# Expert layers: slots inverted by one-hot products, rows gathered and results scattered by each tile

**Profiler page.** One profiled execution on the slowest core, in us unless ns is written; L12 is line 12 of the kernel. 1 busy time (PEld: TensorE's weight loads), 2 busy tenths in 40 slices (PEclk: granted clock), 3 DMA queues, 4 the chain that ended last, 5 costly groups with the idle time before them and its releaser, 6 DMA issues. The chain is left out here.

```text
span 2556.7 us, 35142 instructions
## 1 busy us (share of the span) xinstructions
PE 2035.0 (80%) x12684; PEld 1408.9 (55%) x12684; DVE 1682.9 (66%) x2593; ACT 982.2 (38%) x1605; POOL 1014.8 (40%) x663
## 2 busy tenths in 40 slices
PE   7888829885999924878899789979899972599990
PEld 4555618782344413645566456646566642489990
DVE  5677664544979994788788878897788862122224
ACT  3333100001222201656675476656666740133330
POOL 2122242303425541264576456554566643200005
PEclk9999959997999957989999899999999986799995
DMA  3101036214000002000000000000000002521113
GB/s 140 35 27 65 1 129 226 79 34 130 0 1 0 1 0 85 1 1 1 27 1 1 1 27 1 1 1 1 1 1 1 1 1 89 210 102 38 34 34 103
DMA packets 50816, 104.25 MB, mean 41 GB/s; under 512 B 6084, under 2 KB 39384, under 8 KB 46040
## 3 DMA queue, kind: packets, MB, share of 16 engines
q1 hardware_dynamic: 40440, 52.68, 6.3%
q0 software_dynamic: 10208, 49.33, 5.3%
HBM read 76.80 MB, written 25.17 MB: 40 GB/s over the span
## 5 line engine op out<-in xcount | busy, mean ns | idle before, releaser
L1793 POOL TENSOR_TENSOR x_total<-x_total,x_pt 128x1024 f32<-128x1024 f32 x186 | 439.3, 2362 | 198.0 <-ACT x_pt L1852 182.1
L1873 ACT ACTIVATE x_pt<-PS,x_maskf 128x512 f32<-128x512 f32 x544 | 332.3, 687 | 181.7 <-PE PS L2141 181.2
L1955 DVE TENSOR_TENSOR PS<-x_pt,PS 128x512 f32<-128x512 f32 x480 | 333.2, 694 | 74.3 <-ACT x_pt L1873 37.3
L2112 PE MATMUL PS<-x_pt,x_vs 128*64 128x256 f32 x2176 | 288.2, 406 | 77.6 <-ACT x_pt L1852 72.4
L1973 DVE TENSOR_TENSOR x_pt<-x_pt,PS 128x1024 f32<-128x1024 f32 x320 | 320.2, 1049 | 0.7 <-PE PS L2159 0.7
L1852 ACT ACTIVATE x_pt<-x_pt 128x1536 f32<-128x1536 f32 (+1 forms) x160 | 266.1, 1664 | 50.1 <-DVE x_pt L1973 49.8
L2141 PE MATMUL PS<-x_qs,x_ks 64*128 64x256 f32 x2176 | 281.7, 395 | 1.5 <-ACT x_pt L1873 1.5
L2112 PEld LDWEIGHTS PS<-x_pt,x_vs 128*64 128x64 f32 x2176 | 154.3, 144 | 206.6 <-ACT x_pt L1852 78.3
L1127 DVE COPY m_own<-f_w 128x2048 f32 x62 | 85.9, 1386 | 245.3 <-PE PS L1057 171.9
L1057 PEld LDWEIGHTS PS<-m_xT,m_own 128*128 128x128 f32 x1984 | 235.6, 195 | 9.2 <-DVE m_own L1127 5.1
L1057 PE MATMUL PS<-m_xT,m_own 128*128 128x128 f32 x1984 | 236.8, 279 | 4.6 <-DVE m_own L1127 4.1
(11 more groups left out here) (258 smaller groups left out, 2916.6 us busy)
## 6 DMA issues: line engine op xcount, KB each, us to landing
f_w<-in_L_ffn_w POOLq DMA_DIRECT2D x32, 1024.0 KB, 7.0
m_xin<-xs SPq DMA_DIRECT2D x62, 128.0 KB, 2.2
ys<-m_y SPq DMA_DIRECT2D x62, 128.0 KB, 1.7
a_ctxT<-in_ctxT SPq DMA_DIRECT2D x8, 800.5 KB, 4.5
x_cx<-in_ctx SPq DMA_DIRECT2D x4, 1536.0 KB
xs<-zeros SPq DMA_DIRECT2D x1, 5248.0 KB, 19.6
xs<-zeros SPq DMA_DIRECT2D x1, 3200.0 KB, 14.1
l_w<-in_L_attn_w POOLq DMA_DIRECT2D x6, 512.0 KB, 6.4
```

Of the source, the lines that this page charges most:

```text
L1793: ins = nc.gpsimd.tensor_tensor(total2[:], first, tile[:, 2 * k + 2:2 * k + 4, :], ALU.add)
L1873: nc.scalar.activation(pt[:, s % 2, t, :].rearrange("p (h n) -> p h n", h=2), PS[:, first:first + 2, half], ACT.Identity, bias=maskf[:, b ...
L1955: ins = nc.vector.tensor_tensor(acc, tile, acc, ALU.max)
L2112: mm = nc.tensor.matmul(PS[h * HDX:(h + 1) * HDX, AVB, 0:QN], vs[:, p % 2, t, h * HDX:(h + 1) * HDX], pt[:, u % 2, t, h * QN:(h + 1) * QN] ...
```

**Timings so far.**

| what | before |
|---|---|
| time, median of 3 runs | 2559.51 us |
| the profiled execution's own time | 2558.26 us |
| its span | 2556.7 us |
| TensorE busy (matmul) | 2035.0 us, 80% |
| VectorE busy | 1682.9 us, 66% |
| ScalarE busy | 982.2 us, 38% |
| GpSimd busy | 1014.8 us, 40% |
| mean granted TensorE clock, share of full speed | 0.906 |
| first transposes of the experts' products, layer 0 and 1 | 373.63 and 2195.04 us |
| first gather of the collection, layer 0 and 1 | 571.77 and 2499.95 us |

**Reference program.**

```python
def _L0_ffn_ref(x, Wr, br, ln_g, ln_b, W1, b1, W2, b2):
    router_probs = jax.nn.softmax(xt @ Wr + br, axis=-1)
    gates = jnp.max(router_probs, axis=-1, keepdims=True)
    idx = jnp.argmax(router_probs, axis=-1)
    xn = (xt - mu) * jax.lax.rsqrt(var + LN_EPS) * ln_g + ln_b
    h = jax.nn.relu(onehot-selected xn @ W1[idx] + b1[idx])
    y = (h @ W2[idx] + b2[idx]) * gates

def _L1_ffn_ref(x, gate_w, w1, b1, w2, b2):
    gate_scores = jax.nn.softmax(xf @ gate_w, axis=-1)
    topk_scores, topk_idx = jax.lax.top_k(gate_scores, 2)
    topk_scores = topk_scores / jnp.sum(topk_scores, axis=-1, keepdims=True)
    h = jax.nn.gelu(xf @ w1[e] + b1[e]); y = h @ w2[e] + b2[e]
    out = sum over the two experts of topk_scores * y
x = _layernorm(x + experts(x))
```

**Patch.** The dispatch finds, by equality tests on VectorE and accumulating products on TensorE, which token (or which spare row) sits in each slot. The rows are kept in token order in DRAM: layer 0 writes them normalized (without scale and shift) during the first attention, layer 1 during the cross-attention. Each tile of the products gathers its rows with one indirect DMA and scatters its results with another, straight to token order, both issued by GpSimd; expert weights are loaded from SyncE's queue instead of GpSimd's. In layer 0 ScalarE applies scale and shift with the copy of the transposed tile. The collection loads the results with one plain DMA per group of four tiles and choice, and ScalarE applies its normalization. The bias of the next attention is split in 128 partitions in small steps between the tiles, and the clearing of the list in DRAM goes. `XR` and `YR` are the numbers of buffers for gathered rows and for results in the two layers.

```diff
+XR = (3, 4)
+YR = (2, 3)
...
+            def store_rows(end):
+
+                for t in range(kept[0], end):
+                    sp.wait_ge(xn_ready, t + 1)
+                    sp.dma_start(g["xr0"][(t + 1) % T * P:((t + 1) % T + 1) * P, :], xn[:, t % XN, :]).then_inc(xn_stored[t % XN], 16)
+                kept[0] = max(kept[0], end)
+
...
                         sp.dma_start(xT[:, (b + 1) % 2], g["xT"][b + 1]).then_inc(xT_loaded[(b + 1) % 2], 16)
-            g["clear"](sp, 0)
...
                         .then_inc(x1pb_ready, 1)
+                if tile(g_ - 4):
...
+            def third_statistics(t):
+                dve.wait_ge(x2_ready, t + 1)
+                if t >= 2:
+                    dve.wait_ge(xn_ready, t - 1)
+                statistics(2, t, X[:, t, :], mv3_ready)
+
+            def third_norm(t):
+                dve.wait_ge(rs3_ready, t + 1)
+                if t >= XN:
+                    dve.wait_ge(xn_stored[t % XN], 16 * (t // XN))
+                at = 4 + t % 2
+                nc.vector.tensor_scalar(xn[:, t % XN, :], X[:, t, :], mv[:, at, 0:1], rs[:, at:at + 1],
+                                        ALU.subtract, ALU.mult).then_inc(xn_ready, 1)
 
...
+                        if tile(g_ - 4):
+                            third_norm(g_ - 4)
...
+                        if tile(g_ - 3):
+                            third_statistics(g_ - 3)
...
+        def gather(pool, i):
+
+            pool.indirect_dma_start(out=xin[:, i % XR[layer], :], out_offset=None, in_=g["xr%d" % layer][:, :],
+                                    in_offset=bass.IndirectOffsetOnAxis(ap=source[:, i:i + 1].bitcast(U32), axis=0))\
+                .then_inc(xin_loaded[i % XR[layer]], 16)
...
-            for t in range(T):
-                if layer == 0:
-                    pool.wait_ge(xn_ready, t + 1)
-                for c in range(C):
-                    n = t * C + c
-                    pool.indirect_dma_start(out=xs[:, :], out_offset=bass.IndirectOffsetOnAxis(ap=slot[:, n:n + 1].bitcast(U32), axis=0),
-                                            in_=rows[:, t, :], in_offset=None).then_inc(scattered, 16)
-            pool.wait_ge(scattered, 16 * TC)
...
+            if layer == 1:
+                pool.wait_ge(g["xr1_stored"], g["xr1_stores"])
+            pool.wait_ge(index_ready, 2)
+            for i in range(XR[layer] - 1):
+                gather(pool, i)
...
+            act.wait_ge(more_consts, 6)
+            act.wait_ge(in_tile_ready, 1)
+            nc.scalar.activation(names[:, :, 1, :], in_tile[:], ACT.Copy, scale=token[:]).then_inc(tokens_named, 1)
...
+            link(nc.vector.tensor_tensor_scan(flat(cum), flat(again), PS[:, COUNTS, 0:(N + 1) * E], 0.0, ALU.mult, ALU.add))
+            link(nc.vector.tensor_tensor(more[:], cum[:, :, N:N + 1].to_broadcast([P, E, T]),
+                                         limits[:, None, :].to_broadcast([P, E, T]), ALU.is_gt))
+            link(nc.vector.reduce_sum(ntile[:, 1:E + 1], more[:], AX_X))
+            link(nc.vector.tensor_tensor_scan(tend[:], ones[:, 0:E + 1], ntile[:], 0.0, ALU.mult, ALU.add))
+            link(nc.vector.scalar_tensor_tensor(base[:], tend[:, 0:E, None].to_broadcast([P, E, N]), float(P), cum[:, :, 0:N],
+                                                ALU.mult, ALU.add))
+            dve.wait_ge(ranked, 1)
+            link(nc.vector.tensor_tensor(at[:], PS[:, RANKS, 0:N * E].rearrange("p (e n) -> p e n", e=E), base[:], ALU.add))
+            link(nc.vector.tensor_tensor(at[:], at[:], by_expert[:, :, 1:], ALU.mult))
+            link(nc.vector.reduce_sum(slotf[:], at[:].rearrange("p e n -> p n e"), AX_X))
+            link(nc.vector.tensor_copy(slot[:], slotf[:]))
+            link(nc.vector.tensor_scalar(tile_of[:], slot[:], 7, None, ALU.logical_shift_right))
+            link(nc.vector.tensor_scalar(place_of[:], slot[:], P - 1, None, ALU.bitwise_and))
+            dve.wait_ge(more_consts, 6)
+            nc.vector.tensor_tensor(in_tile[:], tile_of[:, :, None].to_broadcast([P, N, NT]),
+                                    iota[:, None, 0:NT].to_broadcast([P, N, NT]), ALU.is_equal).then_inc(in_tile_ready, 1)
+            for q in range(PARTS):
+                part = slice(q * NP, (q + 1) * NP)
+                nc.vector.tensor_tensor(here[:, part, :], place_of[:, part, None].to_broadcast([P, NP, P]),
+                                        places[:, None, :].to_broadcast([P, NP, P]), ALU.is_equal).then_inc(here_ready, 1)
+                if q == 0:
+                    dve.wait_ge(in_tile_ready, 1)
+                    nc.vector.tensor_tensor(names[:, :, 0, :], in_tile[:], number[:, :, None].to_broadcast([P, N, NT]), ALU.mult)\
+                        .then_inc(tiles_named, 1)
+            link(nc.vector.tensor_tensor(past[:], iotaf[:, :, None].to_broadcast([P, NT + 2, E]),
+                                         tend[:, None, 1:E + 1].to_broadcast([P, NT + 2, E]), ALU.is_ge))
+            link(nc.vector.reduce_sum(tef[:], past[:], AX_X))
+            link(nc.vector.tensor_scalar(tef[:], tef[:], float(E - 1), None, ALU.min))
+            link(nc.vector.tensor_copy(tile_expert[:], tef[:]))
+
+            dve.wait_ge(all_placed, 1)
+            link(nc.vector.tensor_scalar(placed[:], PS[:, PLACED, 0:NT], float(P), None, ALU.mult))
+            link(nc.vector.tensor_tensor(placed[:], placed[:], PS[:, PLACED, NT:2 * NT], ALU.add))
+            link(nc.vector.scalar_tensor_tensor(unused[:], placed[:], 0.0, spare[:], ALU.is_equal, ALU.mult))
+            nc.vector.tensor_tensor(target[:], placed[:], unused[:], ALU.add).then_inc(index_ready, 1)
+            dve.wait_ge(index_ready, 1)
+            nc.vector.tensor_scalar(source[:], target[:], ROWS - 1, None, ALU.bitwise_and).then_inc(index_ready, 1)
...
+            nc.tensor.matmul(PS[:, RANKS, 0:N * E], before[:], by_expert[:, :, 1:], start=True, stop=True).then_inc(ranked, 1)
+            pe.wait_ge(tokens_named, 1)
+            pe.wait_ge(tiles_named, 1)
+            for q in range(PARTS):
+                pe.wait_ge(here_ready, q + 1)
+                for m in range(q * NP, (q + 1) * NP):
+                    mm = nc.tensor.matmul(PS[:, PLACED, 0:2 * NT], here[:, m, :],
+                                          names[:, m].rearrange("p i j -> p (i j)"), start=(m == 0), stop=(m == N - 1))
+            mm.then_inc(all_placed, 1)
...
-            load_x(0)
-            load_x(1)
-            for i in range(NT + 1):
-                if i + 2 < NT:
-                    load_x(i + 2)
-                if i >= 1:
-                    sp.wait_ge(y_ready, i)
-                    sp.dma_start(rows(ys, i - 1), y[:, (i - 1) % 2, :]).then_inc(y_stored[(i - 1) % 2], 16)
-            for q in range(2):
-                sp.wait_ge(y_stored[q], 16 * ((NT + 1 - q) // 2))
+            for e in range(EARLY, E):
+                load_expert(sp, e)
+            sp.wait_ge(w_loaded, 32 * E)
+            if layer == 0:
+                g["l1_load"](sp)
...
         def _(pool):
-            for e in range(EARLY, E):
-                load_expert(pool, e)
-            pool.wait_ge(w_loaded, 32 * E)
-            if layer == 0:
-                g["l1_prepare"](pool, prepared)
+            def scatter(i):
+                pool.wait_ge(y_ready, i + 1)
+                pool.indirect_dma_start(out=ys[:, :], out_offset=bass.IndirectOffsetOnAxis(ap=target[:, i:i + 1].bitcast(U32), axis=0),
+                                        in_=y[:, i % YN, :], in_offset=None).then_inc(y_stored[i % YN], 16)
+
+            for i in range(NT + 1):
+                if i + XN - 1 < NT:
+                    if i >= 1:
+                        pool.wait_ge(xT_done, i)
+                    gather(pool, i + XN - 1)
+                if i >= 1:
+                    scatter(i - 1)
+                if layer == 0:
+                    g["l1_prepare"](pool, prepared, i - 6)
+            for q in range(YN):
+                pool.wait_ge(y_stored[q], 16 * len(range(q, NT, YN)))
...
-                nc.scalar.copy(xT[:, i % 2], PS[:, XB + i % 2, 0:D].rearrange("p (k n) -> p k n", k=KD)).then_inc(xT_ready, 1)
-
-            act.wait_ge(b_loaded, 32)
+                if layer == 0:
+                    for k in range(KD):
+                        ins = nc.scalar.activation(xT[:, i % 2, k, :], PS[:, XB + i % 2, k * P:(k + 1) * P], ACT.Identity,
+                                                   bias=lncols[:, KD + k:KD + k + 1], scale=lncols[:, k:k + 1])
+                else:
+                    ins = nc.scalar.copy(xT[:, i % 2], PS[:, XB + i % 2, 0:D].rearrange("p (k n) -> p k n", k=KD))
+                ins.then_inc(xT_ready, 1)
...
-                    if i >= 3:
-                        dve.wait_ge(y_stored[(i - 1) % 2], 16 * ((i - 1) // 2))
-                    nc.vector.tensor_tensor(y[:, (i - 1) % 2, :], PS[:, YB + (i - 1) % 2, 0:D], b2[:, bass.ds(e * D, D)], ALU.add)\
+                    if j >= YN:
```

(180 more changed lines are left out.)

214 lines of the change are left out of this document (75 added, 139 removed).

**Outcome.** New time over old: 0.9765, so faster.

The changed kernel took 2503.81 us (median of 4 runs, 2494.65 to 2506.51) against 2559.35 us before on the same chips: a ratio of 0.9765, with a 95% interval of 0.9748 to 0.9783. It is 55.5 us faster, and the forecast was 74 us.

A forecast was written before the change was run, and what follows sets the result against it. The prediction took TensorE to wait for the routing where the change acts, and VectorE to bound layer 1's collection after it. Its terms, -23 -33 -24 -6 +8 +8 -4 = -74 us, led from 2559.5 to 2485 us, range 2450 to 2518.

The forecast's parts named there:

- Routing: Before the first transposes, TensorE's idle 37.95 and 52.73 us fall to 15 and 20 us: -23 us layer 0, -33 us layer 1.
- Collections: After the products, plain loads leave VectorE bound: layer 1's end takes 33 us against 57, -24 us; layer 0 -6 us.
- the price of layer 0's products: In layer 0's products each gather stands behind a scatter: 1.4 us for each of 23 tiles, 32 us, net +8 us.
- the 24 us taken off: In layer 0's products, quicker bias splitting and loads no longer waited for give back about 24 us.
- the 32 us: In layer 0's products, gathers behind scatters cost 1.4 us for each of 23 tiles, 32 us before the give-back.
- The third normalization in the first attention: VectorE gets 16 third normalizations in the first attention, 16 us, of which 8 us count on the path: +8 us.
- Layer 1's products: Layer 1 gathers one tile further ahead and gains about 4 us.
- the 4.2 us that the forecast gave to scatter, gather and landing: In layer 0's products, scatter, gather and a landing 1.8 us after it need 4.2 us where 2.8 us are there.

**Why the forecast found the direction and the range, and missed a step.**

The main cause of the measured outcome is that the routing (the dispatch, up to the first transposes) and the collections stopped waiting for indirect transfers issued in a row by GpSimd (48 scatters and 48 gathers before): the two routings are 23.0 and 34.5 us shorter and the two collections 8.9 and 24.7 us, 91 us together. This is read from the two timelines; no run takes that part back alone, and in layer 0 the normalization left the routing together with the scatters. The kernel gained only 55.5 us (52.0 us between the two profiled spans) because 38.1 us went back in layer 0's products, where each tile's gather now stands behind a scatter that waits for a result, and 10.9 us at the ends of the two product blocks. That the time still fell into the range is in part luck: these two cost 41.0 us more than forecast, and other stretches gained more or cost less by 20.5 us.

- Routing, forecast -23 and -33 us, measured -23.0 and -34.5 us. The forecast took TensorE's idle time ahead of the first transposes (37.95 and 52.73 us) and put 15 and 20 us in its place; 13.8 and 20.7 us are left. The equality tests took 3.1 and 6.2 us of VectorE, and two or three gathers are issued where 16 or 32 scatters were. In layer 0 the normalization of the 16 tiles had kept the scatters' pace on VectorE; the forecast priced it in the attention, but didn't name it among what the routing waited for.
- Collections, forecast -6 and -24 us, measured -8.9 and -24.7 us. With plain loads VectorE has its first group after 4 us and works through without a wait, so in layer 1 the stretch is 32.0 us, where 33 us were forecast.
- The step that failed is the price of layer 0's products. The forecast saw the mechanism: the gather stands behind the scatter, 4.2 us are needed and 2.8 us are there. It counted 1.4 us for each of 23 tiles, 32 us, and took off 24 us for quicker bias splitting and for loads no longer waited for: +8 us. It was +38.1 us. Moving the gathers one tile earlier, with the same buffers, parts the two terms: the waits for rows vanish and the stage takes 173.1 us, which is 22.2 us less than the 195.3 us before. So the 24 us taken off were nearly right, and the 32 us were 60.3 us (233.4 less 173.1): 43.4 us of waits, and 16.9 us more for the same matmuls (186.7 instead of 169.9 us), whose mean granted clock was 0.92 instead of 0.98 of 2.4 GHz (the lower level is 1.2 GHz). Only ten of the 19 waits were of the size forecast, 1.3 to 1.4 us. Three, under the weight loads, were 3.7 to 4.7 us, as the gathers landed after 5.0 to 6.0 us instead of 2.8. Six stood behind steps of the bias splitting, which the change puts between scatter and gather, and were 1.5 to 5.3 us. That the gather's place behind the scatter was the cause, and not the traffic or the bias splitting by themselves, is shown from two sides: with the gathers one tile earlier the kernel took 2445.37 us, 58 us less, and with the gathers where they were but the results stored from ScalarE's queue the stage took 173.1 us too.
- Not forecast at all were the ends of the product blocks: from the last result to the collection's first transfer 7.1 and 9.4 us instead of 2.8 and 2.8. With results stored by ScalarE's queue instead of scattered by GpSimd (which leaves out the return to token order) these were 2.2 us. The time grows with the number of DMAs that GpSimd issued in the block: 32 gathers more in layer 1's products, which nobody read, made its end 12.1 us instead of 9.4.
- The third normalization in the first attention was put at 8 us of its 16; the last logits came 1.6 us later, while VectorE was busy for 15.8 us more in the first 333 us (232.45 against 216.70): most of it filled gaps. Another 2.4 us lie in layer 0's routing, which began 2.8 us after the last logits instead of 0.4, with the last normalization and the store of its rows between. Layer 1's products gained 13.0 us where 4 were forecast: before, they waited 11.3 us for rows, and with three tiles of lead they waited for none.

The Trainium skill bears on the 4.2 us that the forecast gave to scatter, gather and landing. Its page "DMA: Bandwidth & Descriptors", section "Anatomy of one DMA — SWDGE (gpsimd) path", gives such a transfer a fixed cost of about 2.0 us and its bytes at 436 GB/s; for 128 KB that is an estimate of 2.3 us. This case's scatters agree, landing 2.4 us after issue in the quiet; the gathers took 2.8 us, half a microsecond more than the estimate, and 6.7 us at the worst under the weight loads. And the page "Perfetto Trace Analysis", section "DMA Instruction — SWDGE (GPSIMD)", says that the profiled end of such an instruction is the end of its descriptors' generation and not of the transfer; the trace agrees, with 0.97 us shown for a gather whose rows were there after 2.8 us.

**What to carry to other kernels.**

When an in-order engine issues both the prefetch and the write-back of a loop, count what each prefetch stands behind, and issue it as early as its buffer is free, not one buffer later: here that one tile was worth 58 us and no memory. Small jobs given to the same engine, here the bias splitting, belong into that count: three of the six longest waits stood behind one. Price a transfer that is on the path at its landing time under the traffic of its own stage, not at its quiet time, and add what the matmuls lose at a lower clock after the waits: here 16.9 us beside 43.4 us. And after taking transfers out of one stage, look at where they went: the ends of the blocks that issue them now are part of the bill.

**What was not expected of the hardware.**

The end of a block waits for more than the landing of GpSimd's last transfer, and the time grows with the number of DMAs that GpSimd issued in the block. From the issue of the last one (a last scatter lands 2.4 us after it) to the first instruction of the next block:

| block | GpSimd's DMAs | us |
|---|---|---|
| routing of layer 0, after | 2 | 3.03 |
| routing of layer 1, after | 3 | 3.13 |
| routing of layer 0, before | 18 | 4.36 |
| routing of layer 1, before | 34 | 5.65 |
| layer 0's products, gathers one tile earlier | 47 | 6.76 |
| layer 0's products, after | 48 | 6.85 |
| layer 1's products, after | 75 | 9.10 |
| layer 1's products with 32 gathers doubled | 107 | 11.78 |

All eight lie within 0.04 us of a line of 2.86 us and 0.083 us for each DMA. The last was forecast before it was run (12.0 us from the last result, measured 12.1), by a line through four of these blocks that counted two DMAs too few in the routings before. The trace has no instruction in that time. All but the two weight loads in each routing before and four small transfers in layer 0's products move 128 rows, so whether the DMAs or their rows count was not tried, and why they count is open.

The second point is that a wait of 3.7 us in front of TensorE cost more than its own length. After it, sixteen products of 3.65 us took 6.35 us. The stage has six waits of 3.39 us and more, and after five of them sixteen products took 5.34 to 6.35 us. After the shortest, of 3.39 us, they took 3.65 us, and after one of 3.44 us 6.26 us. Without the waits the stage's matmuls were 16.9 us shorter (186.70 to 169.85 us) for the same work.
